# Attention on one core: another order of a batch's instructions on VectorE, ScalarE and TensorE

### What does this kernel compute?

```python
# rotation: z = x @ U; x = x + (z @ R - z) @ U.T          (R = expm of a skew matrix, one per batch)
h = modulate(rmsnorm(x, g1, D), scale_msa, shift_msa)
qkv = h @ qkv_w.T + qkv_b
q, k, v = split in 16 heads of 18
q = rmsnorm(q, qg, HEAD_DIM)
k = rmsnorm(k, kg, HEAD_DIM)
q = q * HEAD_DIM ** (-0.5)
attn = jax.nn.softmax(jnp.einsum('bhqd,bhkd->bhqk', q, k), axis=-1)
o = jnp.einsum('bhqk,bhkd->bhqd', attn, v)
o = o @ proj_w.T + proj_b
x = x + gate_msa[:, None, :] * o
h2 = modulate(rmsnorm(x, g2, D), scale_mlp, shift_mlp)
m = jax.nn.gelu(h2 @ fc1_w.T + fc1_b, approximate=True) @ fc2_w.T + fc2_b
x = x + gate_mlp[:, None, :] * m
```

### What was edited?

The order in which three engines run a slot.

No instruction is added or taken away. On ACT the third exponential of a batch (number 2) moves from the start of the next slot to the end of its own, ahead of `squares(.., 0)`; `head_log(.., 0)` moves ahead of exponential 3, and `squares(.., 1)` behind it; `root_log` and `head_squares(.., 1)` change places; the first `high_halves` goes behind all three `high`. On DVE both first steps of the heads' Newton iteration go behind `kv_out(.., 1)`, `head_norm(.., 1)` goes behind the three `low`, and `low_second` goes ahead of the last `x2_tile`. On PE scores 1 go ahead of `from_basis`, scores 4 ahead of the first `values`, and scores 6 behind `to_basis`.

```diff
@@ ScalarE
             def body(batch, centre):
                 if fixed(centre, B):
                     head(0)
-                exponential(batch(-1), 2)
+                head_log(batch(0), 0)
+                exponential(batch(-1), 3)
                 squares(batch(1), 1)
...
-                exponential(batch(-1), 3)
-                head_log(batch(0), 0)
                 heads_out(batch(-1), 0)
                 head_exp(batch(0), 0)
                 normalised_high(batch(-2))
                 exponential(batch(-1), 4)
+                root_log(batch(1))
                 head_squares(batch(0), 1)
-                root_log(batch(1))
                 heads_out(batch(-1), 1)
                 root_exp(batch(1))
                 exponential(batch(-1), 5)
...
+                exponential(batch(-1), 6)
                 head_log(batch(0), 1)
-                exponential(batch(-1), 6)
                 head_exp(batch(0), 1)
                 exponential(batch(-1), 7)
                 high(batch(1), 0)
                 heads_out(batch(-1), 2)
-                high_halves(batch(0), 0)
                 high(batch(1), 1)
-                heads_out(batch(-1), 3)
                 high(batch(1), 2)
...
+                high_halves(batch(0), 0)
+                heads_out(batch(-1), 3)
                 high_halves(batch(0), 1)
                 exponential(batch(0), 0)
                 head_squares(batch(1), 0)
                 exponential(batch(0), 1)
+                exponential(batch(0), 2)
                 squares(batch(2), 0)
@@ VectorE
                 copy_turned(batch(0), 3)
                 head_sums(batch(1), 0)
+                head_guard(batch(1), 0)
                 qk_out(batch(1), 1)
-                head_guard(batch(1), 0)
                 normalised(batch(-1))
...
+                kv_out(batch(1), 1)
                 head_first(batch(1), 0)
+                mean_square(batch(2))
                 head_second(batch(1), 0)
-                kv_out(batch(1), 1)
-                mean_square(batch(2))
                 normalised_low(batch(-1))
...
                 head_sums(batch(1), 1)
                 root_first(batch(2))
-                head_guard(batch(1), 1)
                 head_third(batch(1), 0)
                 root_second(batch(2))
                 head_gain(batch(1), 0)
+                head_guard(batch(1), 1)
+                head_norm(batch(1), 0)
                 root_third(batch(2))
-                head_norm(batch(1), 0)
                 scaled(batch(2), 0)
+                scaled(batch(2), 1)
                 head_first(batch(1), 1)
-                scaled(batch(2), 1)
                 x2_tile(batch(-1), 0)
                 head_second(batch(1), 1)
                 scaled(batch(2), 2)
+                low(batch(2), 0)
                 head_third(batch(1), 1)
                 head_gain(batch(1), 1)
-                low(batch(2), 0)
-                head_norm(batch(1), 1)
                 low(batch(2), 1)
                 low(batch(2), 2)
+                head_norm(batch(1), 1)
                 x2_tile(batch(-1), 1)
+                low_second(batch(1))
                 x2_tile(batch(-1), 2)
-                low_second(batch(1))
+                qk_out(batch(2), 0)
                 reciprocals(batch(0))
...
-                qk_out(batch(2), 0)
                 copy_turned(batch(1), 0)
@@ TensorE
                 turn(batch(0), 2, centre)
+                scores(batch(0), 1)
                 from_basis(batch(2), centre)
...
-                scores(batch(0), 1)
                 scores(batch(0), 2)
                 turn(batch(0), 3, centre)
                 qkv(batch(1), 1, 0, centre)
                 scores(batch(0), 3)
+                scores(batch(0), 4)
                 values(batch(0), 0)
-                scores(batch(0), 4)
                 qkv(batch(1), 1, 1, centre)
                 square_sum(batch(2), centre)
                 values(batch(0), 1)
...
                 scores(batch(0), 5)
-                scores(batch(0), 6)
                 to_basis(batch(3), centre)
...
+                scores(batch(0), 6)
                 project(batch(-1), 0, centre)
                 scores(batch(0), 7)
                 values(batch(0), 2)
```

### What does the profiler show before the change?

The page is one execution under the profiler, slowest core; times in us unless marked ns, Lnnn a source line. Parts: engine busy times, 40 slices in busy tenths (PEclk is TensorE's granted clock), DMA queues, the critical chain, the costliest instruction groups (busy, mean ns, idle before and its releaser), DMA issues.

```text
span 1319.8 us, 33609 instructions
## 1 busy us (share of the span) xinstructions
PE 1246.2 (94%) x11851; PEld 711.9 (54%) x11851; DVE 1029.2 (78%) x2358; ACT 886.6 (67%) x1760; POOL 302.1 (23%) x342
## 2 busy tenths in 40 slices
PE   8998869999999999999999999799999999999997
PEld 5887535555555555555555555454444444444443
DVE  5786578889898999999899998676666766676763
ACT  4785266878777787878778787756556565556562
POOL 3577011111211111221111111102121122121121
PEclk9998988999999999999999999999999999999999
DMA  7621112232313223231322222121211111211111
GB/s 174 177 78 43 30 49 82 86 105 74 117 63 113 83 92 99 76 117 60 117 83 92 95 64 89 61 68 45 89 45 45 44 44 47 84 44 44 44 45 37
DMA packets 71033, 100.44 MB, mean 76 GB/s; under 512 B 20152, under 2 KB 48984, under 8 KB 70872
## 3 DMA queue, kind: packets, MB, share of 16 engines
q1 hardware_dynamic: 70968, 99.57, 24.3%
HBM read 57.06 MB, written 23.07 MB: 61 GB/s over the span
## 4 chain that ended last, share of the span: by engine, by line
PE 81%; DVE 8%; issue 3%; DMA 3%; ACT 2%; SPq 1%; POOL 1%; DVEq 0%; ACTq 0%; POOLq 0%
PE scores L1835 17%; PE ring L1426 9%; PE ring L1479 8%; PE heads_out L1467 8%; PE scores L1848 7%; PE heads_out L1848 7%; PE ring L1439 4%; PE scores L1455 4%; PE scores L612 4%; PE ring L1861 2%; PE ring L1408 2%; PE ring L1396 1%; DVE x2s L1292 1%; PE scores L649 1%; PE ring L1872 1%
## 5 line engine op out<-in xcount | busy, mean ns | idle before, releaser
L973 ACT ACTIVATE pt<-scores 128x1024 f32<-128x1024 f32 x256 | 263.8, 1033 | 144.1 <-PE scores L1455 142.6
L1652 ACT ACTIVATE g<-scores,b1s 128x512 f32<-128x512 f32 x144 | 98.6, 686 | 124.7 <-PE scores L1835 124.1
L1426 PE MATMUL ring<-wh,hha 128*128 128x432 f16 x384 | 134.8, 352 | 30.2 <-DVE hha L1176 28.9
L1765 DVE CAST gh<-g 128x512 f16<-128x512 f32 x144 | 70.6, 490 | 114.3 <-ACT g L1652 113.8
L1835 PE MATMUL scores<-hh,wh 128*128 128x512 f16 x432 | 151.7, 382 | 2.7 <-DVE hh L1755 2.1
L1467 PE MATMUL heads_out<-pt,va 128*32 128x256 f32 x2048 | 137.0, 385 | 2.4 <-ACT OT L982 2.4
L1767 DVE TENSOR_TENSOR pt<-g,gh 128x512 f16<-128x512 f32 x144 | 115.8, 804 | 5.0
L1835 PE MATMUL scores<-hl,wh 128*128 128x512 f16 x288 | 109.7, 381 | 0.0
L1835 PE MATMUL scores<-hh,wl 128*128 128x512 f16 x288 | 109.7, 381 | 0.0
L1479 PE MATMUL ring<-oh,wh 128*128 128x256 f16 x384 | 105.6, 275 | 1.8 <-DVE ol L1282 1.6
L1479 PE MATMUL ring<-ol,wh 128*128 128x256 f16 x384 | 104.7, 273 | 0.0
(11 more groups left out here) (268 smaller groups left out, 3113.2 us busy)
## 6 DMA issues: line engine op xcount, KB each, us to landing
recs<-recs_d SPq DMA_DIRECT2D x128, 128.0 KB, 2.7
xs<-x_in SPq DMA_DIRECT2D x32, 384.0 KB, 3.4
x1k<-x SPq DMA_DIRECT2D x32, 384.0 KB, 2.9
x_d<-x2s SPq DMA_DIRECT2D x32, 384.0 KB, 2.4
y_out<-ys SPq DMA_DIRECT2D x32, 256.0 KB, 2.9
Gb<-G SPq DMA_DIRECT2D x64, 96.0 KB, 3.1
xp<-x_d SPq DMA_DIRECT2D x8, 768.0 KB, 4.8
pt<-x_d SPq DMA_DIRECT2D x8, 768.0 KB, 4.7
```

The costliest lines, as they stand in the source:

```text
L973: nc.scalar.activation(pt[hp % 4][:].rearrange("p e k t -> p (e k t)"), SP[hp % 2][:].rearrange("p e n -> p (e n)"), ACT.Exp).then_inc(p_s ...
L1426: mm = nc.tensor.matmul(o[:, 0:432], x[p][:, k, 128 * t:128 * t + 128], w[:, k, c], start=(n == 0), stop=(n == 6))
L1652: nc.scalar.activation(g[j % 3][:], H1[j % 3][:], ACT.Gelu_apprx_tanh, bias=b1[:, j:j + 1], scale=1.0 / WS).then_inc(g_sb, 1)
L1765: nc.vector.tensor_copy(gh[:, j], g[j % 3][:]).then_inc(gh_sb, 1)
```

### How long did it take before?

| | |
|---|---|
| time, median of 3 runs | 1326.14 us (1325.85 to 1331.45) |
| the profiled execution | 1321.55 us, its span 1319.8 us |
| PE busy in the span | 1246.2 us (94%) |
| DVE busy | 1029.2 us (78%) |
| ACT busy | 886.6 us (67%) |
| POOL busy | 302.1 us (23%) |
| granted TensorE clock, mean | 0.986 |

### What happened to the run time?

New time over old: 1.018, so slower.

The changed kernel took 1353.8 us (median of 4 runs, 1344.62 to 1356.94), the kernel before beside it 1328.8 us (1325.85 to 1331.85). The ratio is 1.018, 95% interval 1.014 to 1.022: about 25 us slower, where 1331 us was forecast.

What follows compares the result with a forecast made beforehand. It took a loop, not PE alone, to bound each slot, with at most 0.9 us a slot to gain. 0.6 us regained against 0.7 to 0.9 lost made 3 to 10 us in all: 1331 us, between 1313 and 1345.

Steps and rivals of the forecast that it cites:

- the wait for the low halves would go and come back at the turn: PE: the wait for the last low half goes, but its 0.6 us a slot turn into a longer wait before the turn.
- the second `head_norm` comes late and eats what `low_second` gains: VectorE: head_norm starts 1.1 us later, ScalarE's halves end 0.7 us later, low_second ends 0.2 us later than before.
- taking the last x2 tile as free to move: End of VectorE's slot: low_second ahead of the last x2 tile could give back up to 0.6 us a slot.
- the sum: Per slot, 0.6 us regained and 0.7 to 0.9 lost: 0.1 to 0.3 us slower, 3 to 10 us in all.
- The logarithm pulled forward: ScalarE: the earlier logarithm meets a later guard, as scores 1 push from_basis back; costs some tenths of a us more.
- The strongest way to be faster: Low halves undisturbed as GpSimd starts later, head_norm less late: low_second gains 0.5 us a slot, giving 1311 us.

### Why was the prediction wrong?

**The main cause of the outcome.** The last x2 tile was put behind `low_second`. SyncE issues its DMAs in program order: the store of x2, the copy of x1, then the store of the softmax reciprocals, the first step of a round trip through DRAM that takes 6.5 us from that issue to `normalised`. The store of x2 waits for the last x2 tile, so the reciprocals went out late, `normalised` waited for them 25.2 us in all against 4.5 us before, and ScalarE, which runs in order, stood behind it for 23.6 us against 5.0 us and delivered everything after it late. Moving the tile back alone took the loss against the kernel before, run beside each, from 1.8% (1353.8 against 1328.8 us) to 0.8% (1337.55 against 1325.59 us), about 13 of 24 us. That the medium is SyncE's queue, and not when the reciprocals are computed, is shown by two runs: computing them earlier took 1356.25 us, with the wait still at 29.3 us; issuing their store first as well took 1339.96 us, with the wait at 2.4 us. The store then went out 1.54 us sooner, and landed 0.7 us sooner as well, so part of the gain is not the queue's wait but the transfers that went out just ahead of it.

Each slot has eight exponentials of the softmax on ScalarE, numbered 0 to 7. Where a slot grew is read from three parts of it, in us, medians of the slots from 300 to 700 us:

| kernel | exponential 0 to 4 | exponential 4 to the end of `low_second` | from there to the next exponential 0 |
|---|---|---|---|
| before the change | 6.64 | 11.49 | 2.95 |
| changed | 7.47 | 11.47 | 3.08 |
| changed, the last x2 tile back | 7.00 | 11.48 | 3.05 |
| changed, reciprocals early | 7.64 | 11.48 | 3.04 |
| the same, their store issued first | 6.99 | 11.53 | 2.98 |
| changed, reciprocals early, `head_norm` back | 7.75 | 10.98 | 3.10 |
| before, with the change's end of VectorE's slot | 7.53 | 10.81 | 2.95 |

The loss sits in the first part, where ScalarE waits for `normalised`: 0.83 us a slot, or 27 of the 28.3 us that the attention lost. With the landing in time 0.35 us of it are left.

The Trainium skill, DMA: Bandwidth & Descriptors, Anatomy of one DMA — SWDGE (gpsimd) path, says of DMA engines in general that they don't wait on semaphores and that any such wait happens on the issuing sequencer before dispatch. The traces agree for SyncE: with the reciprocals computed early, the finished tile (449.23 us) lay until 450.80 us behind a store that waited for another tile (done at 449.53 us) and the copy behind that store.

**Right: the wait for the low halves would go and come back at the turn.** PE's idle time ahead of the QKV products fell from 30.2 to 11.0 us, and that ahead of the turn, some 9.8 us before, was 38.0 us.

**Right in mechanism, slightly off in size: the second `head_norm` comes late and eats what `low_second` gains.** The prediction put the start of `head_norm` 1.1 us later and set 0.6 us regained in a slot against 0.7 us lost there. Counted from the start of exponential 5, `head_norm` starts at 454.40 - 449.37 = 5.03 us before and at 449.88 - 443.78 = 6.10 us after, and `low_second` ends at 458.50 - 449.37 = 9.13 us before and at 452.89 - 443.78 = 9.11 us after, so the two cancel. Each alone is worth more: with only the end of VectorE's slot as the change has it, on the kernel before, exponential 4 to the end of `low_second` took 10.81 us instead of 11.49 us; and with `head_norm` put back ahead of the low halves, the reciprocals early in both, it took 10.98 us instead of 11.48 us, and the kernel 1347.12 us instead of 1356.25 us.

**The step that failed: taking the last x2 tile as free to move.** The prediction counted `low_second` ahead of that tile as up to 0.6 us of pure gain, and let the loss come from ScalarE's and `head_norm`'s lateness alone, 3 to 10 us in all. It followed the tile to VectorE's next work but not to its readers: a store on an in-order queue with a long round trip queued behind it. Its slack could be read before the change: the reciprocals' store was issued 0.51 us behind `low_second`; and from one such issue, at 437.96 us, to `normalised`, at 444.66 us and without a wait, it was 6.7 us, where the round trip takes 6.5 us, so 0.2 us were left. The change used up about 1.15 us (454.55 - 452.89 = 1.66 us from `low_second` to the issue instead of 0.51 us). SyncE in the changed kernel:

```profile
454.55 0.58 SPq L898 DMA_DIRECT2D recs_d<-rsums  x1
457.00 1.71 SPq L905 DMA_DIRECT2D recs<-recs_d  x4
```

What it cost stands between exponential 0 and exponential 4 on ScalarE, here one slot before and one after:

```profile
440.37 1.02 ACT L973 ACTIVATE pt<-scores 128x1024 f32<-128x1024 f32 x1 [4.37 <-PE scores L1455]
447.02 1.03 ACT L973 ACTIVATE pt<-scores 128x1024 f32<-128x1024 f32 x1
```
```profile
456.08 1.02 ACT L973 ACTIVATE pt<-scores 128x1024 f32<-128x1024 f32 x1 [4.05 <-PE scores L1455]
462.42 1.06 ACT L1061 ACTIVATE oh<-OT 128x1024 f16<-128x1024 f32 x1 [0.40 <-DVE OT L1276]
463.38 1.00 ACT L973 ACTIVATE pt<-scores 128x1024 f32<-128x1024 f32 x1
```

It took 447.02 - 440.37 = 6.65 us before and 463.38 - 456.08 = 7.30 us in this slot of the changed kernel, 7.47 us in the median. Of these 0.83 us a slot, the sum had only the tenths that it gave the logarithm. The part that goes when the landing is in time, 7.47 - 7.00 = 0.47 us a slot or 15 us in all, is the term that the sum lacked. The end of VectorE's slot as the change has it, put alone on the kernel before, cost 11 us (1340.07 against 1328.77 us), though by the prediction's sum it could only gain.

**The logarithm pulled forward: the right direction, priced too low.** The prediction gave it some tenths of a microsecond in a slot, at most 0.2 us in the sum. With the x2 tile back, or the reciprocals' store issued first, the landing is in time (4.7 and 2.4 us of waits), and exponential 0 to 4 still took 7.00 and 6.99 us against 6.64 us: 0.35 us a slot, 11 us in all. With the tile back the logarithm starts right behind its guard, and `normalised` takes 1.44 us instead of 1.22 us, so ScalarE gets its output later. No run isolates either, so their shares stay open.

**The strongest way to be faster** rested on low halves that run undisturbed because GpSimd starts later. That came true: the 32-row low half took 0.84 us before and 0.47 us after. It bought nothing, since the path then ran through ScalarE's halves, for which VectorE waited 1.02 us a slot.

**What is left.** With the tile back ahead of `low_second` the kernel was still 0.8% slower than before (interval 0.6 to 1.1%). That rest lies in the 0.35 us between exponential 0 and 4 and in 0.1 us ahead of the next exponential 0; the late `head_norm` only takes away what `low_second` would gain. The two corrections, the tile and `head_norm`, were not run together.

### What carries over to other kernels?

Before an instruction is moved back as harmless, list who waits for its output, the DMA queue too, and then everything that stands behind that DMA in its issuing engine's order; a store that nobody needs soon can hold up one whose data an engine is waiting for. Put the issue with the longest round trip first in the queue, ahead of stores that only have to be done two slots later. And judge a new wait by what follows it: PE's 40.4 us of waits for GpSimd's sum of squares were removed without any gain in time, while the wait that cost time was for a DMA landing, seen on VectorE and ScalarE and not on PE.

### What did the runs show of the hardware?

The chain of four steps through DRAM (store of 16 KB, wait for it, four copies of 128 KB, landing) took 6.5 to 6.7 us from the first issue to the reader, in the median, in each kernel whose reader waited for the landing. In the changed kernel 2.45 us of it lay between the store's issue and the first copy's (454.55 to 457.00 us) and 1.7 us in issuing the four. The first of these depends on what goes out ahead: 2.43 us in the median while the copy of x1 (384 KB) was issued some 0.6 us ahead of the store, 1.67 us with the store issued first of the three, and 1.45 us where the copy had been issued 1.6 us ahead of it. No run varies that distance alone.

GpSimd's second addition of squares took 1.55 us before the change, in the median, while VectorE ran `normalised` from two tiles in SBUF; the first addition, with as many elements, took 0.73 us. In the changed order, with `squares` part 1 back ahead of exponential 3, `normalised` was the slower one of the two: 1.50 us in the median against 1.23 us in the changed kernel. The Trainium skill, SBUF — State Buffer, Who interferes with whom, says that a VectorE instruction with two SBUF inputs contends with a GpSimd instruction that reads SBUF. These times agree with it; no run here takes the overlap alone away.
